# First attention: the vector engine divides a half quad's outputs one step further on in its order

## The edit

VectorE's divide of a half's outputs stands one step later in VectorE's order: behind the two maximum reads of the fourth step of a half instead of behind those of the third. TensorE's and ScalarE's orders stay as they are, and so does the divide after the last quad.

```diff
@@ -1481,9 +1481,9 @@
                         ahead, d = maximum(s)
                         if ahead <= left:
                             read_max(2 * STEPS * i + s + MAX_LEAD, (r + ahead) % RING, d, max_pair(first, s))
-                    if a == 2 and not begin:
+                    if a == 3 and not begin:
                         divide(HALVES * i - 1, i - 1, 1)
-                    if a == KT + 2:
+                    if a == KT + 3:
                         divide(HALVES * i, i, 0)
```

## The computation

```python
q = (hidden_states @ Wq.T + bq).reshape(b, s, HEADS, HEAD_DIM)
k = (hidden_states @ Wk.T + bk).reshape(b, s, HEADS, HEAD_DIM)
v = (hidden_states @ Wv.T + bv).reshape(b, s, HEADS, HEAD_DIM)
q = q * SCALE
scores = jnp.einsum('bqhd,bkhd->bhqk', q, k)
probs = jax.nn.softmax(scores.astype(jnp.float32), axis=-1).astype(scores.dtype)
out = jnp.einsum('bhqk,bkhd->bqhd', probs, v).reshape(b, s, d)
return out @ Wo.T + bo
```

## Where the time went without the edit

| | |
|---|---|
| median of 3 runs | 1446.67 us (1442.53 to 1447.8) |
| the profiled execution's own time | 1445.22 us |
| its span | 1443.5 us |
| TensorE busy | 1253.9 us (87%) |
| VectorE busy | 1051.4 us (73%) |
| ScalarE busy | 866.7 us (60%) |
| maximum reads, line 1451 | 512, 1221 ns each, 610.6 us |
| exponentials, line 1261 | 512, 1021 ns each, 519.6 us |
| divides, line 1468 | 32, at 102.0 to 740.3 us of the span |
| VectorE idle before line 1451 | 41.3 us |

### Profiler output for the unedited kernel

How to read it: one execution, slowest core, us unless ns; L and a number is a source line. 1 busy time by engine, 2 the same in 40 slices (tenths; PEclk the granted TensorE clock), 3 DMA queues, 4 the chain that set the end, 5 groups by cost and what they waited for, 6 DMA issues and landing times.

```text
span 1443.5 us, 29860 instructions
## 1 busy us (share of the span) xinstructions
PE 1253.9 (87%) x9568; PEld 637.5 (44%) x9569; DVE 1051.4 (73%) x1880; ACT 866.7 (60%) x1434; POOL 376.8 (26%) x429
## 2 busy tenths in 40 slices
PE   6599999999999999999985888389997998899992
PEld 3122222222222222222244877245556433698981
DVE  5799999999999999989736333659997411365657
ACT  4278888888888888878873244432224533455544
POOL 5400000000000000000220577156660077344440
PEclk9689999999999999999996799679999899999996
DMA  4400000000000000004161112500000011222215
GB/s 147 143 20 24 23 24 20 11 18 23 24 24 24 22 12 15 24 24 174 60 140 53 33 50 51 201 0 1 1 1 1 1 50 48 60 61 62 61 45 171
DMA packets 53025, 70.20 MB, mean 49 GB/s; under 512 B 8141, under 2 KB 41166, under 8 KB 52410
## 3 DMA queue, kind: packets, MB, share of 16 engines
q1 hardware_dynamic: 44010, 49.61, 10.5%
q0 software_dynamic: 8048, 18.90, 4.6%
q10 hardware_dynamic: 864, 0.26, 0.1%
HBM read 41.68 MB, written 26.75 MB: 47 GB/s over the span
## 4 chain that ended last, share of the span: by engine, by line
PE 57%; ACT 15%; issue 11%; POOL 7%; DVE 5%; DMA 1%; DVEq 1%; ACTq 1%; SPq 1%; POOLq 0%
PE sums L885 14%; ACT xa L1261 11%; PE pair L855 8%; PE pair L908 7%; PE pair L1056 5%; PE pair L1115 4%; PE pair L1067 4%; PE pair L1149 4%; PE pair L1141 4%; POOL arena L790 3%; POOL arena L743 2%; PE turn L869 1%; ACT o_rows L1190 1%; POOL routed_outputs L750 1%; DVE arena L1451 1%
## 5 line engine op out<-in xcount | busy, mean ns | idle before, releaser
L1451 DVE TENSOR_REDUCE arena<-pair 128x2 f32<-128x1024 f32 x512 | 610.6, 1221 | 41.3 <-PE pair L855 28.2
L1261 ACT ACTIVATE xa<-pair 128x1024 f32<-128x1024 f32 x512 | 519.6, 1021 | 114.7 <-PE pair L908 106.6
L885 PE MATMUL sums<-xa,arena 128*32 128x256 f32 x4096 | 329.5, 394 | 11.6 <-ACT o_rows L1190 9.2
L855 PE MATMUL pair<-arena 48*128 48x512 bf16 x1024 | 202.2, 394 | 25.7 <-DVE arena L1451 6.3
L1329 ACT ACTIVATE arena<-pair,arena 128x128 f32<-128x128 f32 x440 | 125.4, 367 | 161.0 <-PE pair L1056 161.0
L908 PE MATMUL pair<-arena 50*128 50x512 bf16 x1024 | 202.0, 390 | 3.5 <-DVE arena L1451 1.7
L885 PEld LDWEIGHTS sums<-xa,arena 128*32 128x32 f32 x4096 | 81.1, 108 | 157.5 <-issue 147.7
L1056 PE MATMUL pair<-arena 128*128 128x128 f32 x880 | 128.0, 290 | 23.1 <-DVE arena L1683 19.1
L908 PEld LDWEIGHTS pair<-arena 50*128 50x128 bf16 x1024 | 49.2, 93 | 201.1 <-issue 123.1
L656 POOL CAST arena<-arena 128x16 bf16<-128x16 f32 x32 | 6.3, 196 | 485.6 <-DVE arena L1459 482.1
L1056 PEld LDWEIGHTS pair<-arena 128*128 128x128 f32 x880 | 110.0, 196 | 35.1 <-DVE arena L1683 22.2
(11 more groups left out here) (248 smaller groups left out, 1349.7 us busy)
## 6 DMA issues: line engine op xcount, KB each, us to landing
arena<-split_parts SPq DMA_DIRECT2D x64, 96.0 KB
arena<-routed_outputs SPq DMA_DIRECT2D x24, 256.0 KB, 3.4
sorted_rows<-xb POOLq DMA_DIRECT2D x3, 1560.0 KB, 10.9
arena<-sorted_rows SPq DMA_DIRECT2D x72, 65.0 KB, 1.8
w_s<-in_w SPq DMA_DIRECT2D x2, 2064.0 KB, 7.9
arena<-split_parts SPq DMA_DIRECT2D x64, 64.0 KB
w_s<-in_w SPq DMA_DIRECT2D x2, 2048.0 KB, 12.4
split_parts<-mixed SPq DMA_DIRECT2D x8, 384.0 KB, 3.5
```

The source lines that it names most:

```text
L855: last = mm(pairs[pair][:, u, :], q_rows[r][at, t, m * P:(m + 1) * P], k_rows[r][at, t, half * BLOCK:(half + 1) * BLOCK], start=True, stop ...
L885: last = mm(sums_bank[VPAD * h:VPAD * (h + 1), cols], v_quad[r][:, kt, h, :], probs[:, (2 * a + t) % 4, u, cols], start=kt == 0 and part = ...
L1261: nc.scalar.activation(probs[:, (2 * a + t) % 4, :, :].rearrange("p u n -> p (u n)"), pairs[score_pair(first, 2 * a + t)][:, :, :].rearran ...
L1451: nc.vector.tensor_reduce(half_max[r][:, m, 2 * t:2 * t + 2, half:half + 1], pairs[pair][:, :, :], AX.X, ALU.max, negate=True)\
```

## On the chip

About level: a run takes 0.45% more time than it did.

The changed kernel takes 1452.55 us (median of 8 runs, 1450.56 to 1456.59), the kernel before 1446.28 us (8 runs, 1442.37 to 1448.4). The ratio is 1.0045, with a 95% interval of 1.0032 to 1.0058: about 6.5 us of loss. (The ratio is taken over the single runs and is not exactly the quotient of the two medians, which lie 6.3 us apart; the same holds for the ratios of the experiments.) The profiled executions have spans of 1448.8 and 1443.5 us.

The account below looks back on a forecast made before the run. The prediction took a TensorE-ScalarE loop to bound the first attention, VectorE close behind. 28 halves times 0.31 us is 8.7 us, so 1446.7 + 8.7 = 1455.4 us; forecast 1455 us, range 1449 to 1460 us.

Parts of the forecast that it names:

- a loop of TensorE and ScalarE sets the pace, with VectorE close behind: First attention: scores, exponential, next maximum tile, sums, next scores set the time; VectorE has no share in the chain.
- the divide was nearly free where it stood: Before the change, 0.56 us of divide fills VectorE's wait for the tile held by TensorE's turn, delaying it about 0.1 us.
- the earlier reads win nothing: Read of part 6 starts 0.09 us earlier, but part 7's tile completes at 312.19, so both end about 313.45, as before.
- the scores of part 10 are where it is lost: Read of part 8 moves from 313.71 to about 314.27; the scores waiting for it start some 0.3 us late.
- VectorE catches up behind it: After the late scores, VectorE's 0.30 us of idle time before 320.03 takes the rest of the delay.
- The count and the sum: Of 31 divides in the loop, 28 cost 0.31 us each, 8.7 us in all; some at beginning and end harmless.
- a late read might still release its scores in time: Late read releases part 10's scores in time, time stays 1446.7 us; chance of within 0.5% was 0.32.

## Looking back

### Why the prediction was right

Eight steps of a half quad are sixteen parts, numbered from 0. In each, TensorE computes a tile of scores and a second tile whose maximum is wanted, ScalarE takes an exponential, and VectorE reads the maximum; the scores of part s wait for VectorE's maximum read of part s - 2. TensorE turns (transposes) the finished outputs behind the third step, and VectorE divides them; at the start of the fifth step VectorE joins the half's maxima.

The measured cause of the loss: VectorE's divide, 0.56 us from the end of the read ahead of it to the start of the next, was moved out of the stretch in which VectorE has to wait for TensorE anyway. Behind the fourth step it makes the maximum read of part 8 start 0.42 us later (3.92 us behind the scores of part 6 instead of 3.50), and the scores of part 10 wait for that read; they start 0.21 us late in the mean (5.17 instead of 4.96 us), and the loop doesn't win this back. With the divide in its late place and TensorE's turn moved along with it, a half quad took 20.89 us, as before, and the kernel 1446.07 us (ratio to before 1.0008); with the late divide alone a half took 21.12 us (ratio 1.0045).

**That a loop of TensorE and ScalarE sets the pace, with VectorE close behind: right.** VectorE had no share in the chain of waits at that place before, and entered it there through this read, with divide and join ahead of it. Moving the join behind that read, with the divide still late and 0.47 us of idle time still open, brought the time down to 1447.96 us (ratio 1.0018): what counts is when that read ends, not how much work VectorE has.

**That the divide was nearly free where it stood: right.** It filled the wait for the tile that TensorE's turn holds up. In the changed kernel this wait shows as 0.47 us of idle time.

**That the earlier reads win nothing: right.** The read of part 7 waits for its own tile, so both kernels end it 3.25 us behind the scores of part 6.

**That the scores of part 10 are where it is lost: right, at 0.21 instead of about 0.3 us.** This term was sized too high, and two errors in it partly cancel. The read of part 8 was forecast at 314.27, 4.06 us behind the scores of part 6, and started at 3.92. The forecast put the 0.56 us of divide on top of the 0.25 us that the join took from read to read; but 0.14 us of those were the join's own wait for the read ahead of it, and the divide now lies over that wait. From the end of the read of part 7 to the start of the next it is 314.24 - 313.57 = 0.67 us instead of 0.81. The other way, the forecast let the scores follow 1.20 us behind the start of the read, and they followed 315.52 - 314.24 = 1.28 us behind it. So the first half examined lost 0.30 - 0.14 + 0.08 = 0.24 us. The forecast took one half for all; in the next one the scores were late by only 336.58 - 331.46 - (336.07 - 331.11) = 0.16 us.

**That VectorE catches up behind it: right, but not by its idle time.** The forecast let the 0.30 us of idle time after the turn of the maxima take the rest of the delay. That idle time is 0.30 us in both kernels. The rest, 0.42 - 0.24 = 0.18 us, was made up by the five reads ahead of it, which took 5.84 instead of 6.02 us. The whole loss per half is 0.225 us, little more than the 0.21 at part 10.

**The count and the sum: 28 halves at 0.31 us, 8.7 us; measured 6.5 us (4.6 to 8.4 by the interval).** The count was close: of the 31 halves with a moved divide, taken from copy to copy of the sums, 29 took longer, by 0.08 to 0.33 us, and two did not. 5.0 us were lost in the 22 halves from the second to the 24th and 0.8 us in the seven behind them, mostly quads whose code stands outside the kernel's `Fori` loop, where the divide is shorter: reciprocal and product start 0.28 us apart there and 0.41 us in the loop. So too large a cost per half was the error, and the forecast of 1455 us lay 2.45 us above the measured 1452.55, on the right side. The chance given to a loss over 0.5% was 0.65, and to a change within 0.5% 0.32. The measured 0.45% is of the second kind, with an interval that reaches over 0.5%, so that line was drawn too confidently.

**That a late read might still release its scores in time:** this was named as the way to no loss. There is such a slack, but it is too short: with the join moved behind the read, the read was still 0.28 us late and the scores 0.09, so some 0.19 us are free and the 0.42 us of the changed kernel are not. No loss at all was had in another way: with only the product moved the read wasn't late, since the product filled the join's wait of 0.14 us, and the kernel took 1445.92 us (ratio 1.0001). VectorE was idle ahead of its reads for 54.2 us then, more than the 51.9 of the changed kernel, so this idle time as such cost nothing.

The spans of the two profiled executions differ by 5.3 us, and not all of that is the change. The changed kernel had reached the first copy of sums 2.0 us earlier (94.17 instead of 96.17 us). Of this 1.24 us were there at the first exponential already (71.33 instead of 72.57 us), for a cause that was not followed up; the rest came in a stretch in which the granted clock differed. Stretch 60 to 80 us; the last three columns are granted clock, DMA share and GB/s; the kernel before:

```profile
60.00:80.00 20.00, 12.88 (x64) 2.59 (x64) 16.30 (x16) 5.69 (x6) 1.44 (x5) 0.50 0.34 119
```

The changed kernel:

```profile
60.00:80.00 20.00, 14.13 (x84) 3.23 (x88) 16.86 (x17) 7.02 (x8) 1.44 (x5) 0.58 0.30 104
```

The clock was at its lower level, 1.2 GHz, for this whole stretch in one and rose to 2.4 GHz near its end in the other. TensorE had been mostly waiting, with 9.91 us busy of the 20 between 50 and 70 us before and 8.47 after. Then 5.75 us were lost from the second to the 31st copy, and of the rest of the kernel 1.4 us more (5.3 - 3.9, the lag at the 31st copy), which were not followed up. The difference of two spans comes near the loss here only because these two cancel in part; the times per half don't depend on them.

The Trainium skill, Perfetto Trace Analysis, section Identifying Performance Opportunities, advises to find the gaps of the engine that one optimizes and the semaphore that ends each. The trace agrees where this is done on the pacing engine: the gap ahead of the scores of part 10 on TensorE, ended by VectorE's read, is where the time was lost. The 0.47 us on VectorE ahead of line 1451, ended by line 855, are what the change opened, but a gap on VectorE moved the time only where a wait of the loop hung on it.

### What to carry to other kernels

An engine that is off the chain of waits, but closely behind it, has places where extra work is free, namely where it waits for a tile of the pacing engine, and places where it isn't. Before moving work on it, look at the gap it leaves and, in the new place, at the time between the end of the next result and the start of the instruction that waits for it. In this kernel only what went beyond that slack cost (0.42 us late, 0.19 free, 0.24 lost), and it cost this in each round. Count also the waits that the moved work can lie over. If work must move, move the stall that hid it along, or split it so that each part has a wait to fill; a same-engine wait of 0.14 us is such a place too.

### What the runs showed of the hardware

VectorE's reads of 128x1024 elements take 1220 ns each by their own start and end, yet start closer than that when none has to wait. With both divide and join late, four reads in a row took 4.62 us, so they started (4.62 - 1.22) / 3 = 1.13 us apart. The five of the changed kernel took 5.84 us, (5.84 - 1.22) / 4 = 1.16 apart in the mean, and those of the kernel before 1.20, as some of them waited for their tile. Consecutive ones overlap in the records, and against the loop's pace of (4.96 - 2.48) / 2 = 1.24 us a part a VectorE that is late can catch up by some 0.1 us a read. The Trainium skill, Perfetto Trace Analysis, section Optimizing Scalar/DVE Operations, says that half of the data-access overhead, the acknowledgement of the write, overlaps with the next instruction; the trace agrees, in that the distance is shorter than the duration.

The pieces of a divide, 0.26 and 0.29 us long, leave 0.16 us of idle time between them, since the product waits for the reciprocal. With other work between them, 0.29 us of idle time stood behind the reciprocal and none ahead of the product: in the kernel with only the product moved, that wait was paid by nobody.
